# Low-rank factors of the first feed-forward part: one f16 matrix with its halves side by side, two passes over the tokens, stacks of four groups; first inner tile with its up product ahead

## What was changed

The A matrices are multiplied by 64 and stored as f16 halves side by side: 32 columns of the high half, then 32 of the rest. One pass then multiplies both halves, and two passes (high and low half of the tokens) take the place of three. The rows of the result are x A by the high half, and x A by the rest. Each stack now has four groups of 32 rows: `main` and `low` are ScalarE's copy of both, `again` is a second ScalarE copy of `main`, and `rest` is VectorE's difference between the bank and `main`. B has a copy in each of the four groups, the `again` group with the rest of B. Three memsets at VectorE's start go; B of gate and up is loaded eight times (before: six), A of gate and up twice (before: four), A of down once (before: three). GpSimd makes A in three operations instead of two, on half or a third of the columns. In blocks 1 to 3 the first inner tile multiplies up ahead of gate.

```diff
-R3 = 3 * RANK
+A2 = 2 * RANK
+A_SCALE = 64.0
...
-    stack = [sb("xa_gate", [R3, BLK], F16), sb("xa_up", [P, BLK], F16), sb("xa_down", [R3, BLK], F16)]
...
+    stack = [sb(name, [P, BLK], F16) for name in ("xa_gate", "xa_up", "xa_down")]
+    def rows(main, low, again, rest):
+        return dict(main=main, low=low, again=again, rest=rest, own=slice(main.start, low.stop))
+    QUARTERS = [slice(n * RANK, (n + 1) * RANK) for n in range(P // RANK)]
+    stack_rows = [rows(*QUARTERS), rows(*QUARTERS[2:], *QUARTERS[:2]), rows(*QUARTERS)]
...
                 elif kind == "A":
-                    nc.gpsimd.tensor_copy(w0["A_hi"][:, dst], view).then_inc(split_step, 1)
...
-                    nc.gpsimd.tensor_tensor(w0["A_lo"][:, dst], view, w0["A_hi"][:, dst], ALU.subtract).then_inc(chunk_done, 1)
+                    nc.gpsimd.tensor_scalar(view, view, A_SCALE, 1.0, ALU.mult, ALU.mult).then_inc(split_step, 1)
+                    pool.wait_ge(split_step, steps[0] + 1)
+                    nc.gpsimd.tensor_copy(parts[:, :, 0, :], src).then_inc(split_step, 1)
...
+                    nc.gpsimd.tensor_tensor(parts[:, :, 1, :], src, parts[:, :, 0, :], ALU.subtract).then_inc(chunk_done, 1)
...  (ScalarE)
-                rows = stack_rows[i][0]
-                nc.scalar.activation(stack[i][rows], bank[b][rows], ACT.Copy, scale=LR).then_inc(stack_hi, 1)
+                own, main, again = (stack_rows[i][part] for part in ("own", "main", "again"))
+                nc.scalar.activation(stack[i][own], bank[b][own], ACT.Copy, scale=LR).then_inc(stack_hi, 1)
+                wait(act, stack_hi, 6 * j + 2 * i + 1)
+                nc.scalar.activation(stack[i][again], stack[i][main], ACT.Copy).then_inc(stack_hi, 1)
...  (VectorE)
-            nc.vector.memset(B_stage[R3:P, 0:INT0P], 0.0).then_inc(B_step, 1)
-            nc.vector.memset(B_stage[0:RANK, INT0P:2 * INT0P], 0.0).then_inc(B_step, 1)
-            nc.vector.memset(stack[1][0:RANK, :], 0.0).then_inc(B_step, 1)
...
-            dve.wait_ge(B_in, 16 * 6)
+            dve.wait_ge(B_in, 16 * 8)
...  (TensorE)
-                split_products(bank[XA][:], [p for k in range(KT) for p in passes(
-                    Ah[:, k * P:(k + 1) * P], Al[:, k * P:(k + 1) * P], xh[k], xl[k])]).then_inc(xa_done, 1)
+                split_products(bank[XA][:], [(A[:, k * P:(k + 1) * P], a) for k in range(KT)
+                                             for a in (xh[k], xl[k])]).then_inc(xa_done, 1)
...
+                    if o == 0 and not first:
+                        up_main()
+                        gate_main()
+                    else:
+                        gate_main()
+                        up_main()
...
                     if o == 0:
+                        wait(pe, stack_hi, 6 * j + 4)
                         wait(pe, stack_done, 3 * j + 2)
...  (down_rank)
-                        for n, (w, a) in enumerate(passes(Ah[:, A], Al[:, A], h_hi[:, o, :], h_lo[:, o, :])):
-                            mm = nc.tensor.matmul(bank[HA][0:R3, :], w, a, start=(o == 0 and n == 0),
-                                                  stop=(o == OT0 - 1 and n == 2))
+                        for n, a in enumerate((h_hi, h_lo)):
+                            mm = nc.tensor.matmul(bank[HA][0:A2, :], A_o, a[:, o, :], start=(o == 0 and n == 0),
+                                                  stop=(o == OT0 - 1 and n == 1))
```

More of the change, by code:

```diff
@@ L250, in phase_layer0 @@
 def phase_layer0(nc, t, sem, sb, bank, x_sb, xnT_hi, xnT_lo, ident, region, w1, norm1, key_dram):
-    GU_COLS = KT * 4 * RANK
-    A_COLS = GU_COLS + OT0 * R3
+    GU_COLS = KT * 2 * A2
+    A_COLS = GU_COLS + OT0 * A2
     w0 = dict(
         gate=sb("w0_gate", [P, KT, INT0P], F16), up=sb("w0_up", [P, KT, INT0P], F16), down=sb("w0_down", [P, OT0, D], F16),
-        A_hi=sb("w0_A_hi", [P, A_COLS], F16), A_lo=sb("w0_A_lo", [P, A_COLS], BF16),
+        A=sb("w0_A", [P, A_COLS], F16),
         B=sb("w0_B", [P, 2 * INT0P + D], F16),
@@ L309, in add_A @@
         chunks.append(("A", [(view[:, :, c * RANK:(c + 1) * RANK], t[name + "_A"].rearrange("(k p) r -> p k r", p=P))
-                             for c, name in enumerate(names)], slice(at, at + n * len(names) * RANK)))
+                             for c, name in enumerate(names)], slice(at, at + n * len(names) * A2)))
         return len(chunks)
     def add_B(name, at, cols):
-        view = staged(len(chunks), cols, R3)
-        chunks.append(("B", [(view[c * RANK:(c + 1) * RANK, :], t[name + "_B"]) for c in range(3)], slice(at, at + cols)))
+        view = staged(len(chunks), cols)
+        chunks.append(("B", [(view[c * RANK:(c + 1) * RANK, :], t[name + "_B"]) for c in range(4)], slice(at, at + cols)))
         return len(chunks)
@@ L323, in add_int @@
         return len(chunks)
-    A_READY = add_A(("gate", "gate", "up", "up"), 0, KT)
+    A_READY = add_A(("gate", "up"), 0, KT)
     PAIRS = [slice(o, min(o + 2, OT0)) for o in range(0, OT0, 2)]
     GATE_READY, UP_READY = zip(*((add_int("gate", pair), add_int("up", pair)) for pair in PAIRS))
-    add_A(("down",) * 3, GU_COLS, OT0)
+    add_A(("down",), GU_COLS, OT0)
     down_dram = t["down_q"].rearrange("(o p) d -> p o d", p=P)
@@ L345, in phase_layer0 @@
     g, u, s = sb("g0", [P, 2, BLK]), sb("u0", [P, 2, BLK]), sb("s0", [P, 2, BLK])
-    stack = [sb("xa_gate", [R3, BLK], F16), sb("xa_up", [P, BLK], F16), sb("xa_down", [R3, BLK], F16)]
-    stack_rows = [(slice(0, 2 * RANK), slice(0, RANK), slice(2 * RANK, R3)),
-                  (slice(2 * RANK, P), slice(2 * RANK, R3), slice(RANK, 2 * RANK)),
-                  (slice(0, R3), slice(2 * RANK, R3), slice(2 * RANK, R3))]
+    stack = [sb(name, [P, BLK], F16) for name in ("xa_gate", "xa_up", "xa_down")]
[3 more added lines that the diff above has]
+    stack_rows = [rows(*QUARTERS), rows(*QUARTERS[2:], *QUARTERS[:2]), rows(*QUARTERS)]
     scaled = s
@@ L363, in phase_layer0 @@
     pool_turns, sp_turns, dve_turns = sem("pool_turns"), sem("sp_turns"), sem("dve_turns")
-    LR = LR_SCALE * LRA
+    LR = LR_SCALE * LRA / A_SCALE
     UNDO = 1.0 / (LRA * LRB)
@@ L406, in _ @@
                     for m, name in enumerate(("gate_B", "up_B")):
-                        for c in range(m, m + 3):
+                        for c in range(P // RANK):
                             sp.dma_start(B_stage[c * RANK:(c + 1) * RANK, m * INT0P:(m + 1) * INT0P], t[name]).then_inc(B_in, 16)
@@ L451, in split_chunk @@
                 elif kind == "A":
-                    view = staged(i, dst.stop - dst.start)
-                    nc.gpsimd.tensor_copy(w0["A_hi"][:, dst], view).then_inc(split_step, 1)
-                    steps[0] += 1
-                    pool.wait_ge(split_step, steps[0])
-                    nc.gpsimd.tensor_tensor(w0["A_lo"][:, dst], view, w0["A_hi"][:, dst], ALU.subtract).then_inc(chunk_done, 1)
-                else:
-                    view = staged(i, dst.stop - dst.start, R3)
-                    mid = slice(RANK, 2 * RANK)
+                    view = staged(i, (dst.stop - dst.start) // 2)
+                    src = view.rearrange("p (n r) -> p n r", r=RANK)
+                    parts = w0["A"][:, dst].rearrange("p (n two r) -> p n two r", two=2, r=RANK)
+                    nc.gpsimd.tensor_scalar(view, view, A_SCALE, 1.0, ALU.mult, ALU.mult).then_inc(split_step, 1)
+                    pool.wait_ge(split_step, steps[0] + 1)
+                    nc.gpsimd.tensor_copy(parts[:, :, 0, :], src).then_inc(split_step, 1)
+                    steps[0] += 2
+                    pool.wait_ge(split_step, steps[0])
+                    nc.gpsimd.tensor_tensor(parts[:, :, 1, :], src, parts[:, :, 0, :], ALU.subtract).then_inc(chunk_done, 1)
+                else:
+                    view = staged(i, dst.stop - dst.start)
+                    again = stack_rows[2]["again"]
                     pool.wait_ge(chunk_done, i)
@@ L463, in split_chunk @@
                     pool.wait_ge(split_step, steps[0] + 1)
-                    nc.gpsimd.tensor_copy(w0["B"][0:R3, dst], view).then_inc(split_step, 1)
+                    nc.gpsimd.tensor_copy(w0["B"][:, dst], view).then_inc(split_step, 1)
                     steps[0] += 2
                     pool.wait_ge(split_step, steps[0])
-                    nc.gpsimd.tensor_tensor(w0["B"][mid, dst], view[mid, :], w0["B"][mid, dst],
+                    nc.gpsimd.tensor_tensor(w0["B"][again, dst], view[again, :], w0["B"][again, dst],
                                             ALU.subtract).then_inc(chunk_done, 1)
@@ L569, in stack_part @@
             def stack_part(j, i, b):
-                wait(dve, stack_hi, 3 * j + i + 1)
-                _, src, lo = stack_rows[i]
-                nc.vector.scalar_tensor_tensor(stack[i][lo], bank[b][src], LR, stack[i][src],
+                wait(dve, stack_hi, 6 * j + 2 * i + 1)
+                main, rest = stack_rows[i]["main"], stack_rows[i]["rest"]
```

(55 more changed lines are left out.)

## The computation

```python
H = 512; I = 1376; R = 32
def _qlinear(x, q, scale, A, Bm):
    w = (q.astype(jnp.float32) - Q_ZERO) * (scale * Q_STEP)[:, None]
    y = jnp.einsum('bsh,oh->bso', x, w)
    return y + LR_SCALE * (x @ A @ Bm)

g = _qlinear(x, gate_q, gate_scale, gate_A, gate_B)
u = _qlinear(x, up_q, up_scale, up_A, up_B)
h = jax.nn.silu(g) * u
return _qlinear(h, down_q, down_scale, down_A, down_B)
...
x = x + _L0_attn_ref(xn, ...) + _L0_ffn_ref(xn, ...)
x = x + _L1_attn_ref(xn, ...) + _L1_ffn_ref(xn, ...)
```

## Baseline

| | before |
|---|---|
| median of 3 runs | 2444.3 us (2442.31 to 2445.22) |
| profiled execution | 2444.89 us, span 2443.1 us |
| TensorE matmul busy (PE) | 2359.3 us, 97% of the span, 15265 matmuls |
| VectorE (DVE) busy | 1796.2 us, 74% |
| ScalarE (ACT) busy | 1447.0 us, 59% |
| GpSimd (POOL) busy | 1522.3 us, 62% |
| granted TensorE clock, mean | 0.99 |

### Its profile

One profiled execution on the slowest core, in us unless ns is written; L12 is line 12 of the kernel. 1 busy time (PEld: TensorE's weight loads), 2 busy tenths in 40 slices (PEclk: granted clock), 3 DMA queues, 4 the chain that ended last, 5 costly groups with the idle time before them and its releaser, 6 DMA issues.

```text
span 2443.1 us, 49672 instructions
## 1 busy us (share of the span) xinstructions
PE 2359.3 (97%) x15265; PEld 1264.5 (52%) x15564; DVE 1796.2 (74%) x3023; ACT 1447.0 (59%) x2480; POOL 1522.3 (62%) x1309
## 2 busy tenths in 40 slices
PE   7999989999999999999999999999999999999995
PEld 3444444444555555555555555555555555555553
DVE  8677653656777777777777777777777777777777
ACT  6345423224666666666666666666666666666663
POOL 3344335575666777766666676677776666666663
PEclk9999999999999999999999999999999999999998
DMA  8001010000332222222222222222222222222233
GB/s 258 23 24 30 26 26 1 26 17 33 82 67 60 59 66 66 69 63 63 68 59 61 65 63 66 59 59 68 66 68 64 64 66 59 61 64 63 66 85 120
DMA packets 347493, 151.18 MB, mean 62 GB/s; under 512 B 296096, under 2 KB 317600, under 8 KB 346944
## 3 DMA queue, kind: packets, MB, share of 16 engines
q1 hardware_dynamic: 345344, 146.52, 24.3%
q10 hardware_dynamic: 2112, 4.19, 0.5%
HBM read 75.13 MB, written 8.40 MB: 34 GB/s over the span
## 4 chain that ended last, share of the span: by engine, by line
PE 73%; DVE 1%; issue 1%; ACT 0%; SPq 0%; DMA 0%; DVEq 0%
PE bank L2015 46%; PE bank L2007 26%; DVE y_sum L1875 0%; DVE y_sum L2000 0%; SPq L1419 0%; ACT y_sum L1003 0%; DMA kT_lo<-region 0%; DVE y_sum L1021 0%; DVE x_sb L1849 0%; DVE x_sb L1024 0%; PE bank L2163 0%; DVE x_sb L1866 0%; DVE bank L1831 0%; ACT region L1601 0%; DVE region L1812 0%
## 5 line engine op out<-in xcount | busy, mean ns | idle before, releaser
L1875 DVE TENSOR_TENSOR y_sum<-bank,y_sum 128x512 f32<-128x512 f32 x496 | 333.5, 683 | 91.5 <-PE bank L2007 91.5
L2007 PE MATMUL bank<-ow_hi,x_sb 128*128 128x512 f16 x1024 | 388.9, 380 | 12.0 <-DVE y_sum L1875 7.4
L2015 PE MATMUL bank<-xnT_hi,w_lo 128*128 128x512 f16 x1024 | 388.1, 379 | 6.6
L1508 POOL TENSOR_TENSOR region<-region 128x512 bf16<-128x512 f32 x128 | 161.7, 1263 | 370.8 <-ACT region L1630 370.8
L2015 PE MATMUL bank<-xnT_hi,w_hi 128*128 128x512 f16 x1024 | 388.1, 379 | 3.5 <-PEq L1032 1.8
L2015 PE MATMUL bank<-xnT_lo,w_hi 128*128 128x512 bf16 x898 | 340.3, 379 | 0.0
L2015 PE MATMUL bank<-xsum_hi,w_lo 128*128 128x512 f16 x768 | 291.9, 380 | 5.0
L2015 PE MATMUL bank<-xsum_hi,w_hi 128*128 128x512 f16 x768 | 292.1, 380 | 0.2 <-ACT region L1601 0.2
L860 POOL TENSOR_TENSOR w_lo<-w_stage,w_hi 128x1792 bf16<-128x1792 f32 x64 | 229.8, 3591 | 78.2 <-ACT w_hi L856 78.1
L2015 PE MATMUL bank<-xsum_lo,w_hi 128*128 128x512 bf16 x673 | 256.1, 380 | 0.0
L1601 ACT ACTIVATE region<-bank 128x512 f32<-128x512 f32 x256 | 152.7, 597 | 162.9 <-PE bank L2015 162.9
(11 more groups left out here) (258 smaller groups left out, 5869.3 us busy)
## 6 DMA issues: line engine op xcount, KB each, us to landing
w_stage<-proj_w_dram SPq DMA_DIRECT2D x128, 256.0 KB, 2.8
ow_stage<-out_w_dram SPq DMA_DIRECT2D x32, 256.5 KB, 2.7
w_stage<-w_dram SPq DMA_DIRECT2D x24, 224.0 KB, 2.6
x_spill<-x_sb SPq DMA_DIRECT2D x4, 1024.0 KB, 4.1
x_sb<-x_dram SPq DMA_DIRECT2D x3, 1024.0 KB, 11.2
region<-gate_q_dram SPq DMA_DIRECT2D x5, 512.0 KB, 10.1
region<-up_q_dram SPq DMA_DIRECT2D x5, 512.0 KB, 9.3
region<-down_q_dram SPq DMA_DIRECT2D x5, 512.0 KB, 4.4
```

The lines of the kernel that those rows point to most:

```text
L1508: nc.gpsimd.tensor_tensor(k_lo[:, b, half(n)], k_f[:, half(n)], k_hi[:, b, half(n)], ALU.subtract).then_inc(k_lo_done, 1)
L1875: nc.vector.tensor_tensor(yt, bank[C_BANK[n % 2]][:], yt, ALU.add).then_inc(y_done, 1)
L2007: mm = nc.tensor.matmul(out, w, a, start=start and n == 0, stop=stop and n == len(pairs) - 1)
L2015: mm = nc.tensor.matmul(out[:], w, a, start=n == 0 and not onto, stop=n == len(pairs) - 1, skip_group_check=onto)
```

## Timing with the edit

Change in run time: -0.35%.

The changed kernel takes 2435.93 us (median of 7 runs, 2432.96 to 2439.21); the kernel before took 2444.47 us in 7 runs of the same comparison (2442.31 to 2447.58). The ratio is 0.9965, with a 95% interval of 0.9953 to 0.9976: 5.9 to 11.5 us faster.

A forecast was written before the change was run, and what follows sets the result against it. TensorE was taken to bound the first layer's four blocks. Gains of 6.8 us (down), 1.9 us (seams) and 0.3 us (start) sum to 9.0 us, giving 2435.3 us, range 2429 to 2440.

The forecast's parts named there:

- main reason: In the first layer's four blocks TensorE is the bound, its matmuls without a gap but for short waits at the seams.
- the low-rank product of h: Down, 11 matmuls fewer per block: 2.4 us won in block 0 and 4.4 us in blocks 1 to 3, 6.8 us.
- the seams: Three block changes: gate starts as before, the stack's matmul at about 194.75 instead of 195.38; 0.6 us each, 1.9 us.
- the start of block 0: First block: up to 0.9 us could be won, but eight loads of B may delay VectorE; 0.3 us counted.
- The price per matmul: TensorE, first layer: one matmul costs 0.216 us, from sixteen products between the gate product and the stack's matmul.
- The wait for the last h_lo: Down's last tile, blocks 1 to 3: TensorE waits about 0.9 us, leaving some 1.5 of 2.37 us per block.

## Afterwards

### Why the prediction was right, and where its sum was not

The forecast was 2435.3 us, and 2435.93 us came. Its main reason holds, but two of its three terms were too high, and that the total came so close is partly luck. It counted 6.8 us for the low-rank product of h, 1.9 us for the seams (where one block's down products end and the next block begins) and 0.3 us for the start of block 0; the traces of before and after show 7.1 us, 1.2 us and a loss of 1.6 us. By the traces the first feed-forward part became 6.0 to 6.7 us shorter (it ends at 343.44 us, against 350.11 and 349.48 us in two traces of the kernel before), where the prediction counted 9.0 us. The medians differ by 8.5 us, with an interval of 5.9 to 11.5 us, in which 6.0 to 6.7 us lie as well as 9.0 us. Behind the first part runs unchanged code, and it took between 2088.4 and 2094.1 us in eight traces, 2093.0 and 2088.4 us in the two of the kernel before; the prediction took it to shift as a whole. What the medians show beyond the 6.0 to 6.7 us is no larger than this scatter.

**The main cause: TensorE ends last, and 44 of the 60 matmuls left out, those of the low-rank product of h, come through.** With a third pass of that product put back alone, the kernel took 2444.47 us, 1.0009 of before (0.9999 to 1.0019). From the first such product on, the first part then took 266.54 us, 8.64 us more than in the changed kernel; before the change it was 266.16 us. 44 matmuls at 0.216 us are 9.5 us, of which 0.7 us is a wait of 0.24 us in three blocks that goes away with them. The price per matmul, which the prediction took from the distance of their starts, was right.

**The wait for the last h_lo**, the low half of h's last tile, which VectorE makes. With fewer matmuls ahead of it TensorE was to wait 0.9 us for it in each of three blocks; it waited 0.24 us. The prediction took the time at which h_lo ended from the trace before; it ended 9.15 us after the last inner tile's matmul with the gate stack instead of 9.52 us, for a reason that was not looked for. And a cost came that was not foreseen: four changes a block between matmuls of 64 and of 128 columns, each 0.31 us from start to start instead of 0.216; three of them lie ahead of this wait and fill some 0.3 us of it, an estimate from these distances. From the first such product to the next block's gate product 1.84 us were left in blocks 1 and 2, where 1.5 us was counted, and 2.11 us in block 0, where 2.37 us was. With 128 columns in that product the gaps were gone, and the wait was 0.59 us.

**The seams.** The prediction said that with the up product ahead of gate's, and the low-rank product x A shorter, VectorE's two stacks of x A would end last and leave 0.6 us of 2.3 us per seam. It came so at two of three: at the seams of blocks 1/2 and 2/3 the distance from gate to the stack's matmul fell by 0.60 us, and the matmul waited 0.96 us for VectorE. At the first seam it did not fall at all (3.51 us, before 3.46 us): there VectorE's last addition to x, ahead of the stacks, takes 1.45 us, before the change and after it, and 0.79 us at the seam of blocks 1 and 2. These are the addition and the stack's matmul at the first seam, and the addition at the second, in the changed kernel:

```profile
115.05 1.45 DVE L698 TENSOR_TENSOR x_sb<-x_sb,s 128x512 f32<-128x512 f32 x1
117.99 0.39 PE L777 MATMUL bank<-xa_gate,w_B 128*128 128x512 f16 x1 [1.61 <-DVE xa_up L582]
...
190.28 0.79 DVE L698 TENSOR_TENSOR x_sb<-x_sb,s 128x512 f32 x1
```

So 1.2 us came, not 1.9; the 0.6 us had been read at one seam and counted for all three. With gate ahead of up again in the changed kernel, the first part took 1.27 us longer from the first product of h on. The 12 matmuls of x A that are gone in blocks 1 to 3, 2.6 us, bought nothing by themselves: with gate ahead again, the wait in front of it at the seam of blocks 1 and 2 was 2.27 us, the 1.41 us of before and just four matmuls more. With up ahead, TensorE waits 3.5 us in all at the three seams for the up stack.

**The start of block 0 was the term with the wrong sign.** Predicted: 0.3 us won, with a late B, loaded eight times instead of six, as a caution. Measured: in the changed kernel's trace the first product of h starts 1.6 to 2.2 us later than in the two traces of before. VectorE could scale B only at 20.26 us instead of 17.2, the first matmul with a stack waited 3.50 us, and then TensorE ran at half clock. The size of the loss is uncertain: in three more traces with the same loads that product began at 83.92 us and, twice, at 85.37 us, against 85.54 us here and 83.95 and 83.33 us before. The granted clock of the stretches up to 28.2, 29.1 to 32.6 and from 32.8 us in the changed kernel (the columns: length, busy time and instructions of PE, PEld, DVE, ACT and POOL, granted clock, DMA share, GB/s):

```profile
24.70:28.20 3.50, 0.02 (x1) 0.02 (x1) 3.41 (x4) 0.69 (x1) 1.40 (x2) 1.00 1.08 363
29.10:32.60 3.50, 3.28 (x9) 1.25 (x9) 3.39 (x11) 0.89 (x2) 0.72 (x1) 0.51 1.09 358
32.80:42.00 9.20, 9.15 (x48) 4.67 (x48) 7.23 (x19) 7.96 (x12) 2.72 (x3) 1.00 0.75 246
```

In the middle one it is 0.51, the lower level of 1.2 GHz, behind 3.5 us without a matmul. No further loss shows from it: from the stack's matmul to the first product of h 57.33 us went by, 57.84 us before. Part of the late B is the two added loads: added alone to the kernel before, they moved the scaling from 17.2 to 18.43 us in one trace. With six loads in the changed kernel it began at 18.86 us, and with eight at 19.00 to 20.43 us in four traces. The rest comes with what else the change does at the start: two loads of A fewer, so that the issue of B begins at 5.33 instead of 6.99 us, and other GpSimd operations on A. Which of these it is stays open.

So from the first product of h on, 8.26 us were won: 8.64 from that product and 1.2 at the seams, less some 1.6 us in changes of width (4 x 4 x 0.1 us, an estimate from the two distances). Without the seams that is 7.1 us, against 6.8 predicted. The start gave 1.6 us back, and 6.67 us are left, in the traces of before and after the change.

### What to carry to other kernels

Work taken from the engine that ends last comes through only up to the next wait on that path, and the wait is read from the other engines' fixed order: of 1.4 us of wait in front of one product, 0.5 us stayed there and 1.0 us arose in front of the next. Read such a wait at each place where it is to be counted: one of three seams gave nothing. Prepare with more copies only what is not on the path at the start: two loads more, added to the kernel before, moved VectorE's first use of B by 1.2 to 1.3 us. And when an effect of a few us sits in a kernel of 2.4 ms, compare the stretch that the change touches in two traces of the same kernel first; here it repeated to 0.01 us, and the rest to 4.6 us.

### What the runs showed of the hardware

A change from matmuls of 128 columns of weights to 64, or back, costs about 0.1 us: starts 0.31 us apart instead of 0.216, gone when the narrow ones were widened to 128. With 96 columns, in the kernel before, there was no such gap: the first product of h started 0.22 us after its neighbour (83.73 to 83.95 us). The weight loads (PEld) differ too: the first load of 64 columns starts together with its matmul, where the load of 96 columns starts 0.21 us ahead of its own, under the matmul before it. First the changed kernel, then the kernel before:

```profile
160.39 0.11 PEld L791 LDWEIGHTS bank<-h_hi,w_A 128*64 128x64 f16 x1 [0.42 <-issue]
160.39 0.40 PE L791 MATMUL bank<-h_hi,w_A 128*64 128x512 f16 x1
...
160.56 0.12 PEld L772 LDWEIGHTS bank<-h_hi,w_A_hi 128*96 128x96 f16 x1
160.77 0.38 PE L772 MATMUL bank<-h_hi,w_A_hi 128*96 128x512 f16 x1
```

The Trainium skill says in "TensorEngine Tiling (Array Packing)", under Key Properties, that a change of the tiling mode drains TensorE; the trace agrees that such a change costs time, if 64 columns are another mode, which no run here shows directly.

In the changed kernel VectorE's h_lo of the last tile, in block 1, took 2.40 us where that of the tile before took 0.69 us: a product on GpSimd started at 166.55 us, 0.07 us ahead of it, ran for 1.93 us, and h_lo ended 0.54 us behind it. The Trainium skill says in "SBUF — State Buffer", under "SBUF: two separate sides", that a VectorE operation with two SBUF inputs and a GpSimd operation that reads SBUF share a pair of ports under an exclusive lock, and that the later one waits for the whole instruction of the other; these times agree.
